# A selective-scan block: the fourth token tile scaled on GpSimd, a reordered head and tail, exps placed ahead, and products in one-tile instructions

## The edit

- The fourth token tile is multiplied by a broadcast row of C on GpSimd before it is transposed (`z`, from `crow_d` by way of `c_bc`). Its four transposes add up in `pY` as tokens x channels, and ScalarE copies `pY` into `y` at the section's end (`take_y`), where TensorE turns it like the other three. `q`, ScalarE's scaling and the transposes into `pH` for this tile are gone; the tiles of all slots alternate between the two `pH` banks.
- The head: input loads are spread over two queues, the second section's x is loaded beside the first's, channel tiles 2 and 3 of the first convolution are done on VectorE, which also does Relu, delta and du of section 0; `yd` and `res` of section 0 are moved into its scan.
- Four exps of a section (positions 42 to 45) are written to SBUF (`hn`, `hnT`) ahead of the SiLU steps at positions 41.
- Expert weights are loaded with two semaphores in place of one, `h2` and `r2` are signalled apart, and the tail has another order.
- GpSimd's products are done one channel tile at a time, one per position, in place of two channel tiles at positions 0 and 2.

```diff
-            def product(i, pr):
+            def product(i, dt):
                 S, n = i // NS, i % NS
-                if n == 0:
-                    gp.wait_ge(s_du, 2 * S + pr + 1)
-                if pr == 0:
+                if n == 0 and dt % 2 == 0:
+                    gp.wait_ge(s_du, 2 * S + dt // 2 + 1)
+                if dt == 0:
                     gp.wait_ge(s_b[i // 2 % 2], 16 * (i // 4 + 1))
-                    wait(gp, s_hT, JT * (i - HB + 1))
+                    wait(gp, s_hT, NV * (i - HB + 1))
+                    wait(gp, s_z, i - HB + 1)
...
-                two = slice(2 * pr, 2 * pr + 2)
-                gp.tensor_tensor(h[:, i % HB, two, :], du[:, S % 2, two, :],
-                                 b_bc[:, i // 2 % 2, i % 2:i % 2 + 1, :].to_broadcast((P, 2, TL)), ALU.mult
+                gp.tensor_tensor(h[:, i % HB, dt, :], du[:, S % 2, dt, :], b_bc[:, i // 2 % 2, i % 2, :], ALU.mult
                                  ).then_inc(s_dbu, 1)
+            def scale_tile(j):
+                gp.wait_ge(s_scan, KI * (j + 1))
+                gp.wait_ge(s_c[j // 2 % 2], 16 * (j // 4 + 1))
+                wait(gp, s_bt, j - ZB + 1)
+                gp.tensor_tensor(z[:, j % ZB, :, :], h[:, j % HB, :, LA * P:],
+                                 c_bc[:, j // 2 % 2, j % 2:j % 2 + 1, :].to_broadcast((P, KI, P)), ALU.mult).then_inc(s_z, 1)
...
-                    if i + 1 < SLOTS and p in (0, 2):
-                        product(i + 1, p // 2)
+                    if i + 1 < SLOTS:
+                        product(i + 1, p)
+                    if p == 1 and i > 0:
+                        scale_tile(i - 1)
...
+        def exp_place(i, dt):
+            S, e = i // NS, KI * (i % NS) + dt - AHEAD
+            if S == NSEC - 1 or not 0 <= e < 4:
+                return pA[dt % 2][:, :]
+            return (hn if e < 2 else hnT)[:, :, :].rearrange("p a c -> p (a c)")[:, e % 2 * TL:(e % 2 + 1) * TL]
...
-            def scale_tile(j):
-                S, n = j // NS, j % NS
-                if n == 0:
-                    act.wait_ge(s_ppf, emptied(S, "ct"))
-                act.wait_ge(s_hT, JT * j + LA + 1)
-                wait(act, s_bt, j - QB + 1)
-                nc.scalar.activation(q[:, j % QB, :], pH[LA % 2][:, :], ACT.Copy,
-                                     scale=C_t[:, S % 2, LA, n:n + 1]).then_inc(s_qa, 1)
+            def take_y(S):
+                act.wait_ge(s_bt, NS * (S + 1))
+                act.wait_ge(s_yT, JT * S + 1)
+                nc.scalar.copy(y[:, S % 2, 0, :], pY[:, :]).then_inc(s_yz, 1)
...
-                if lt == 1:
-                    wait(pe, s_qa, j)
-                else:
-                    wait(pe, s_yv, NV * j + (0, 0, 1, 2)[lt])
-                for dt in range(KI):
-                    last = nc.tensor.transpose(pH[lt % 2][:, dt * P:(dt + 1) * P], h[:, j % HB, dt, lt * P:(lt + 1) * P],
-                                               ident[:, :])
+                wait(pe, s_yv, NV * j + lt - 1)
+                for dt in range(KI):
+                    last = nc.tensor.transpose(pH[(NV * j + lt) % 2][:, dt * P:(dt + 1) * P],
+                                               h[:, j % HB, dt, lt * P:(lt + 1) * P], ident[:, :])
                 last.then_inc(s_hT, 1)
-            def turn_back(j):
-                pe.wait_ge(s_qa, j + 1)
+            def turn_z(j):
+                pe.wait_ge(s_z, j + 1)
                 for dt in range(KI):
-                    last = nc.tensor.matmul(pY[:, dt * P:(dt + 1) * P], q[:, j % QB, dt * P:(dt + 1) * P], ident[:, :],
-                                            start=False, stop=(j % NS == NS - 1), is_transpose=True, skip_group_check=True)
+                    last = nc.tensor.matmul(pY[:, dt * P:(dt + 1) * P], z[:, j % ZB, dt, :], ident[:, :], start=False,
+                                            stop=(j % NS == NS - 1), is_transpose=True, skip_group_check=True)
                 last.then_inc(s_bt, 1)
...
```

More of the change, by code:

```diff
@@ L25 @@
 NM = 8
-HB, QB = 3, 2
+HB, ZB = 3, 2
 NV = 3
@@ L97, in steps @@
         return [(name, piece) for name in names.split()]
[L98 to L102, removed]
+    up, down, oproj = "up0 up0b up0_out up1 up1b up1_out", "down downa downb downc down_out", "oproj oproja oprojb oprojc"
+    order = steps(oproj + " x1 x1_rs", 3, 3) + steps(up + " gelu", 2, 2) + steps("xh", 3, 3) + steps(oproj, 3, 2)
+    order += steps("xhT xhT_out sel0 sel0_out sel1 sel1_out", 3, 3) + steps("down downa downb downc", 2, 2)
+    order += steps("x1 x1_rs", 3, 2) + steps("sel_exp sel", 3, 3) + steps("down_out eout eoutb fin", 2, 2)
+    order += steps("xh xhT xhT_out", 3, 2)
     order += steps(up + " gelu", 3, 3) + steps(up + " gelu", 3, 0)
[L104 to L107, removed]
+    order += steps(down, 3, 3) + steps(up + " gelu", 3, 1) + steps("eout eoutb fin", 3, 3)
+    order += steps(down, 3, 0) + steps(up + " gelu", 3, 2) + steps("eout eoutb fin", 3, 0)
+    order += steps(down, 3, 1) + steps("eout eoutb fin", 3, 1)
+    order += steps(down, 3, 2) + steps("eout eoutb fin", 3, 2)
     return order
@@ L385, in pre @@
                     sp.wait_ge(s_hx, k + 1)
[L386 to L392, removed]
+                    sp.dma_start(hx_d[k * TL:(k + 1) * TL, :].rearrange("(j p) d -> p j d", p=P), x_of(k)).then_inc(s_hxd, 16)
+                    if k + 1 < NSEC and (k + 1) % 2 == 0:
+                        b = (k + 1) // 2
+                        sp.dma_start(pre_row[:, :], mods_d[b:b + 1, 0:3 * D].to_broadcast((P, 3 * D))).then_inc(s_prow, 16)
+                    if 0 < k < NSEC - 1:
                         sp.wait_ge(s_hxd, 16 * (k + 1))
@@ L529, in pre @@
                     gp.wait_ge(s_hxm, k + 1)
-                    gp.tensor_tensor(x_t[:, :, :], x_t[:, :, :], hm[:, :, :], ALU.add).then_inc(s_hx, 1)
+                    gp.tensor_tensor(x_of(k), x_of(k), hm[:, :, :], ALU.add).then_inc(s_hx, 1)
                 for u in range(2):
                     two = slice(2 * u, 2 * u + 2)
-                    if step == f"delta{u}":
+                    if k > 0 and step == f"delta{u}":
                         gp.wait_ge(s_lp, 4 * k + 2 * u + 2)
@@ L536, in pre @@
                                          ).then_inc(s_dl, 1)
-                    if step == f"du{u}":
+                    if k > 0 and step == f"du{u}":
                         gp.wait_ge(s_dl, 2 * k + u + 1)
@@ L565, in _ @@
             for pos in range(64):
-                if pos == 3:
-                    gp.wait_ge(s_cw, 32)
-                    for kk in range(KI):
+                if pos in (3, 9):
+                    if pos == 3:
+                        gp.wait_ge(s_cw, 32)
+                    for kk in (0, 1) if pos == 3 else (2, 3):
                         for tap in range(KC):
-                            gp.tensor_scalar(diag_w[:, kk, tap, :], ident[:, :], cw_c[:, kk, tap:tap + 1], None, ALU.mult)
-                        last = gp.tensor_scalar(diag_D[:, kk, :], ident[:, :], D_c[:, kk:kk + 1], None, ALU.mult)
+                            last = gp.tensor_scalar(diag_w[:, kk, tap, :], ident[:, :], cw_c[:, kk, tap:tap + 1], None,
+                                                    ALU.mult)
+                    if pos == 9:
+                        for kk in range(KI):
+                            last = gp.tensor_scalar(diag_D[:, kk, :], ident[:, :], D_c[:, kk:kk + 1], None, ALU.mult)
                     last.then_inc(s_dgw, 1)
@@ L627, in scan_part @@
                 if i < SLOTS:
-                    exp(i, p)
+                    at = KI * (i % NS) + p - AHEAD
+                    if i // NS == NSEC - 1 or not 0 <= at < 4:
+                        exp(i, p)
+                    if i // NS < NSEC - 1 and at == -1:
+                        for e in range(4):
+                            exp(i // NS * NS + (AHEAD + e) // KI, (AHEAD + e) % KI)
                     if p == 1 and i % 2 == 1 and 2 <= (i + 3) // 2 < SLOTS // 2:
                         fetch_b((i + 3) // 2)
-                if p == 0 and 0 <= i - 2 < SLOTS:
-                    scale_tile(i - 2)
+                    if p == 1 and i % 2 == 1 and (i + 1) // 2 < SLOTS // 2:
+                        fetch_c((i + 1) // 2)
                 if p == 1 and 0 <= i - 1 < SLOTS:
                     keep_last(i - 1)
+                if p == 2 and i >= NS and i % NS == 1:
+                    take_y(i // NS - 1)
             def pre(step, k):
@@ L705, in pre @@
                     src = bank_of(k, b)[:, :]
-                    nc.scalar.activation(du[:, k % 2, kk, :], src, ACT.Abs, bias=dtb_c[:, kk:kk + 1])
+                    last = nc.scalar.activation(du[:, k % 2, kk, :], src, ACT.Abs, bias=dtb_c[:, kk:kk + 1])
+                    if k == 0:
+                        last.then_inc(s_ppf, 1)
+                        return
                     nc.scalar.activation(delta[:, k % 2, kk, :], src, ACT.Relu, bias=dtb_c[:, kk:kk + 1]).then_inc(s_ppf, 1)
@@ L710, in pre @@
```

(91 more changed lines are left out.)

194 lines of the change are left out of this document (116 added, 78 removed).

## The computation

```python
h = layernorm(x) * (1 + ca) + sa                       # modulation from silu(c) @ wmod
xr = layer_norm(h, w, b) @ in_proj_w
xs, res = xr[..., :512], xr[..., 512:]
xs = silu(causal_depthwise_conv(xs, conv_w, conv_b))   # 4 taps
dr, B, C = split(xs @ x_proj_w)                        # 128, 16, 16
delta = softplus(dr @ dt_proj_w + dt_proj_b)
h_t = exp(delta * A) * h_{t-1} + (delta * xs) * B      # per channel and state, along the tokens
y = sum_over_states(h_t * C) + xs * D
x = x + ga * ((y * silu(res)) @ out_proj_w + h)
# then: x = x + gb * FFN(layernorm(x) * (1 + cb) + sb), expert chosen from the last token
```

## Baseline

| what | before |
| --- | --- |
| time, median of three | 1317.7 us |
| the profiled execution: time / span | 1313.41 / 1311.6 us |
| VectorE (DVE) busy | 1008.5 us, 77% |
| TensorE (PE) busy, mean granted clock | 1005.8 us, 77%; 0.887 |
| GpSimd (POOL) busy | 775.1 us, 59% |
| ScalarE (ACT) busy | 764.4 us, 58% |
| scan of one channel tile, mean, without / with a carried-in state | 1211 / 1271 ns |
| y update by VectorE, mean | 727 ns |

### One profiled run, no edit

How to read it: one execution, slowest core, us unless ns; L and a number is a source line. 1 busy time by engine, 2 the same in 40 slices (tenths; PEclk the granted TensorE clock), 3 DMA queues, 4 the chain that set the end, 5 groups by cost and what they waited for, 6 DMA issues and landing times.

```text
span 1311.6 us, 14721 instructions
## 1 busy us (share of the span) xinstructions
PE 1005.8 (77%) x4776; PEld 683.8 (52%) x4776; DVE 1008.5 (77%) x1326; ACT 764.4 (58%) x1241; POOL 775.1 (59%) x438
## 2 busy tenths in 40 slices
PE   5836965797688786988788696897779776767768
PEld 1314534554554465654565465653665455656657
DVE  5048988998998678896888778896798658998710
ACT  1424675557556665666666666465766566556442
POOL 4266759765874478663966368673876449576100
PEclk8967997899698797997899797997899887978879
DMA  4112110300032021300140221210121221410010
GB/s 120 38 48 61 49 51 32 111 33 33 33 133 81 24 82 64 97 33 18 40 141 32 73 74 56 100 61 17 41 105 41 72 70 47 146 61 24 1 41 32
DMA packets 55358, 79.39 MB, mean 61 GB/s; under 512 B 14570, under 2 KB 43118, under 8 KB 54254
## 3 DMA queue, kind: packets, MB, share of 16 engines
q1 hardware_dynamic: 46066, 44.89, 10.7%
q10 hardware_dynamic: 9216, 33.56, 7.4%
HBM read 62.42 MB, written 16.02 MB: 60 GB/s over the span
## 4 chain that ended last, share of the span: by engine, by line
PE 43%; DVE 17%; issue 13%; POOL 12%; ACT 11%; DMA 2%; SPq 1%; ACTq 0%; DVEq 0%; POOLq 0%
PE pH L1021 10%; DVE y L842 7%; POOL h L514 7%; DVE h L832 6%; PE pp L1103 5%; PE pp L1090 4%; PE pq L1172 4%; PE pp L1118 4%; POOL delta L535 2%; PE pq L1160 2%; PE pY L1029 2%; PE pq L1209 2%; POOL du L539 2%; PE pp L1133 2%; ACT L591 2%
## 5 line engine op out<-in xcount | busy, mean ns | idle before, releaser
L514 POOL TENSOR_TENSOR h<-du,b_bc 128x1024 f32<-128x1024 f32 x256 | 599.9, 2362 | 359.6 <-PE pH L1021 237.0
L1021 PE MATMUL pH<-ident,h 128*128 128x128 f32 x2048 | 351.3, 302 | 214.9 <-DVE y L842 199.3
L1021 PEld LDWEIGHTS pH<-ident,h 128*128 128x128 f32 x2048 | 265.9, 154 | 380.4 <-DVE y L842 214.6
L607 ACT ACTIVATE pA<-delta,A_c 128x512 f32<-128x512 f32 x512 | 351.1, 692 | 189.6 <-DVE h L832 186.6
L832 DVE TENSOR_TENSOR_SCAN h<-pA,h 128x512 f32<-128x512 f32 x256 | 307.8, 1211 | 142.3 <-ACT pA L607 88.5
L832 DVE TENSOR_TENSOR_SCAN h<-pA,carry,h 128x512 f32<-128x512 f32 x256 | 322.7, 1271 | 49.0 <-ACT pA L607 48.8
L842 DVE SCALAR_TENSOR_TENSOR y<-pH,C_t,y 128x512 f32<-128x512 f32 x384 | 278.9, 727 | 29.8 <-PE pH L1021 29.6
L617 ACT ACTIVATE q<-pH,C_t 128x512 f32<-128x512 f32 x128 | 87.7, 685 | 152.3 <-PE pH L1021 152.3
L1090 PE MATMUL pp<-hnT,w_in 128*128 128x512 f32 x248 | 127.3, 602 | 15.3 <-ACT hnT L645 10.8
L1103 PE MATMUL pp<-xpre,diag_w 128*128 128x512 f32 x240 | 121.2, 611 | 0.0
L1029 PE MATMUL pY<-ident,q 128*128 128x128 f32 x512 | 84.4, 292 | 0.0
(11 more groups left out here) (196 smaller groups left out, 1140.0 us busy)
## 6 DMA issues: line engine op xcount, KB each, us to landing
b_bc<-brow_d ACTq DMA_DIRECT2D x64, 512.0 KB, 3.7
yg_d<-yg_s SPq DMA_DIRECT2D x7, 1024.0 KB, 3.9
yg_c<-yg_d SPq DMA_DIRECT2D x12, 512.0 KB, 5.3
x_t<-in_L_attn_x SPq DMA_DIRECT2D x8, 512.0 KB, 4.8
hx_d<-x_t SPq DMA_DIRECT2D x8, 512.0 KB, 3.1
w<-in_L_ffn_W SPq DMA_DIRECT2D x8, 512.0 KB, 4.0
hx_c<-hx_d SPq DMA_DIRECT2D x12, 256.0 KB, 5.4
out<-x SPq DMA_DIRECT2D x12, 256.0 KB, 2.2
```

The source lines that it names most:

```text
L514: gp.tensor_tensor(h[:, i % HB, two, :], du[:, S % 2, two, :], b_bc[:, i // 2 % 2, i % 2:i % 2 + 1, :].to_broadcast((P, 2, TL)), ALU.mult) ...
L607: nc.scalar.activation(pA[dt % 2][:, :], delta[:, S % 2, dt, :], ACT.Exp, scale=A_c[:, dt, n:n + 1]).then_inc(s_dA, 1)
L1021: last = nc.tensor.transpose(pH[lt % 2][:, dt * P:(dt + 1) * P], h[:, j % HB, dt, lt * P:(lt + 1) * P], ident[:, :])
```

## Timing with the edit

Run time went down by 4.0%.

The kernel with the change took 1265.88 us (median of four, 1264.86 to 1267.17) beside 1318.06 us for the kernel before on the same chip: a ratio of 0.9604, 95% interval 0.9589 to 0.962. Some 52 us are gone.

The account below looks back on a forecast made before the run. The prediction took a loop between ScalarE's exps and VectorE's scans over two PSUM banks as the bound: 1317.7 - 25 - 70 + 12 - 5 = about 1230 us. It predicted 1228 us, 8 times in 10 between 1175 and 1275.

Parts of the forecast that it names:

- Head: Before the first scan: gate-projection matmuls and yd moved behind the start, half the first convolution on VectorE; start about 25 us earlier.
- Loop, gross: Loop of scans: a third to a half of about 180 us of VectorE waits counted as won, 70 us.
- GpSimd: Loop: GpSimd takes over the fourth tile; tight where next section's delta and du stand in its queue, 12 us back.
- the two terms, 50 and 164 us: GpSimd's added work: 256 pairs of one-tile products cost 50 us more, 128 scalings of 1279 ns cost 164 us.
- Tail: After the last scan: the end gets a better order, 5 us less.
- The one-tile products: GpSimd's products: two instructions of 1279 ns replace one of 2362 ns, 256 pairs cost 50 us more.
- The strongest way to the other side: GpSimd's 205 us more delay VectorE's products; neither 70 us nor head kept, ends near 1335 us; slower given 0.05.

## Looking back

### Why the prediction was right in its direction and too low in its time

**The main cause.** The time fell from 1318.06 to 1265.88 us because the first scan started 18.9 us earlier, the loop of scans became 22.6 us shorter and the tail 4.8 us (by the profiled executions, which lie 46.3 us apart). The loop's 22.6 us are a balance. Writing four exps of a section ahead of the SiLU block brought 19.7 us: without them alone the loop took 1146.73 in place of 1127.05 us. The rest of the new loop, above all that the fourth token tile no longer goes through ScalarE and a second transpose, brought some 30 us: with neither the exps ahead nor the full scaling on GpSimd the loop took 1119.91 us in place of 1149.62. Scaling that tile on GpSimd took 27 to 28 us back: with only 8 of its 128 tokens scaled, which leaves most of that tile's output out, the loop took 1098.81 us with the exps ahead (28.2 us less), and 1119.91 in place of 1146.73 without them (26.8 less). With 26.8 us the three give 22.6 by construction; that the cost is 28.2 in the other pair says that the parts nearly add up. These are single profiled executions. By the ratios of the medians the exps ahead are worth 21 us and the scaling costs 26, and an execution of the kernel behind the 30 us was 15 us shorter than the profiled one, so that figure is the loosest.

**Head: 25 us forecast, 18.9 measured.** The prediction moved the gate projections and half of the convolution off the chain ahead of the first scan. That chain has indeed lost the 16 gate matmuls (8.57 us) and one of two groups of 16 convolution matmuls (6.87 us); no run put the head back alone. The size was a third too large. The first section with the work moved into it took 5.6 us longer than before (146.0 against 140.4, from scan to scan), as forecast in kind.

**Loop, gross: 70 us forecast, some 50 measured.** The prediction counted a third to a half of VectorE's waits, put at 180 us, as won. Over the loop the two waits that it named, for exps and for transposed tiles, were 137.3 and 28.8 us, 166 in all. With the change the one for exps is 76.9 us and the one for tiles 37.6. The mechanism was right and the size was not. A part of what is missing lies in the last slot of a section: also in the kernel with neither the exps ahead nor the full scaling it took 77.5 us in sum, against 67.7 before, through the wait at the row loads told below (with the exps ahead and 8 of 128 tokens scaled it took 77.7 us, and 62.0 with later loads).

**GpSimd: 12 us forecast, 27 to 28 measured. This step failed.** "I take 5 us back in part of the sections, 12 us in all" rested on GpSimd's work, which was counted rightly: the two terms, 50 and 164 us, add up to 214 us (the prediction wrote 205), and GpSimd's busy time in the loop rose by 214.7, from 740.5 to 955.2 us. But it looked only at GpSimd's queue. There it was nearly right: with 8 of 128 tokens scaled, the last two slots of the sections became 14 us shorter in sum. The term that it left out is VectorE's own instructions: VectorE's busy time fell from 998.77 to 983.61 us by the same edit, for the same 1238 instructions, so 15.2 of the 28 us are VectorE's instructions, grown longer for as long as GpSimd was at work. The largest share, 6.6 us, is that of `hm<-x_t`, which reads two tiles of SBUF: four of them took 1.79 us in a slot before, with GpSimd standing for most of it, and 3.77 us after, the first two beside its products; the mean went from 691 to 1022 ns and, with 8 of 128 tokens scaled, back to 746. The 1x8 instructions that choose the expert have 5.4 us.

The Trainium skill, "SBUF — State Buffer", section "Who interferes with whom", says that a VectorE instruction with two SBUF inputs contends with a GpSimd instruction that reads SBUF, and that the later one waits for the whole of the other. The trace agrees, in both directions: VectorE's four `hm<-x_t` took 3.77 us with GpSimd's products beside the first two, and GpSimd's 128x4 sum took 1.08 us under a scan with both inputs in SBUF, and 202 ns on average before. That a lock on the port is the mechanism is the page's word; the runs show the lengthening, and that for `hm<-x_t` it falls with GpSimd's work.

**A wait that the prediction did not see.** ScalarE issues the loads of the B and C rows from its own queue, and the load must wait for GpSimd's products of that slot. Where the next section's delta and du stand in GpSimd's queue, ScalarE stood 4.95 us in front of it, and VectorE 3.51 us for the exps behind it. With the loads issued two positions later, nothing else changed, the kernel took 1248.07 us, 14 us less by the ratios (0.9497 against 0.9604), and the last slot of the sections 70.8 us in sum in place of 88.6 (67.7 before). This gain is the same with 8 of 128 tokens scaled on GpSimd (18.3 us of the loop) and with all of them (18.2), so it is not a part of the 28. Whether the kernel before would gain by the later loads too was not run.

**Tail: 5 us forecast, 4.8 measured.** The size held; no run undid the new order of the tail alone.

**The one-tile products** were forecast to cost 50 us of GpSimd's time and cost 46. With them alone undone the ratio was 0.959 (0.9563 to 0.9617) against 0.9604: no difference can be told. With two-tile products VectorE's idle time was 16.3 us shorter and its busy time 9.0 us longer.

**The strongest way to the other side** had GpSimd's added work fall almost wholly on the path. Of 128 us of it taken away, the loop got 28 back, between a fifth and a quarter, and it left the head untouched.

All three misses go the same way: 6 us in the head, some 20 in the loop's gross gain and 15 to 16 in GpSimd's cost, together the 42 us between the 88 forecast and the 46 by which the profiled execution became shorter. So the range held with no error making up for another.

What stays open: how the 30 us divide between ScalarE's deleted scaling, the deleted transposes, the one-tile products and the new order of the `pH` buffers.

### What to carry to other kernels

When work is moved to an engine with slack, ask not only whether its queue holds it but whose instructions get longer beside it: compare the busy time of the bottleneck engine for the same instructions, before and after, and not its idle time alone. A load that is issued from a compute engine's queue, as that of the rows here (4.95 us of standing), holds up what stands behind it until its buffer is free; put the issue behind the work that others need first. And separate a bundle by its parts: here one part of the loop brought 20 us, the others some +30 and -28, and the one-tile products, taken alone, nothing that could be measured.

### What had not been expected of the hardware

VectorE's 128x256 instruction with two SBUF inputs went from 691 to 1022 ns on average with one-tile products on GpSimd beside it, and to 1244 ns with two-tile products. A 128x512 scan reading its factors from SBUF took up to 1767 ns on average in place of 1214 from PSUM. This mean hides two values: in six of seven sections the first of the two scans from `hnT` took 1.2 to 1.3 us, while GpSimd's product beside it grew, to 1.84 us in the section shown, and the second took 2.2 us. Nor did the mean fall much with 8 of 128 tokens scaled on GpSimd (1767 to 1642 ns, and 1754 to 1752 with a carried-in state). The scans from `hn` had 1254 ns, at a place where GpSimd mostly stands or waits itself. Placing the exps in SBUF thus costs VectorE 7.2 us of busy time (998.77 against 991.54 us without it), inside its gain of 19.7.
